# Moving the copies of k's first parts one unit earlier in SyncE's order

### What is the reference?

```python
# layer 0
xq, xkv = ada_ln(x, cond), ada_ln(ctx, cond)
x = x + attention(xq @ Wq + bq, xkv @ Wkv + bkv) @ Wp + bp
# block 1
x = x + gate_a * (self_attention(modulate(ln(x))) @ W_proj + b_proj)
x = x + cross_attention(ln(x), ln(ctx)) @ W_cproj + b_cproj
x = x + gate_m * (gelu(modulate(ln(x)) @ W_mlp1 + b_mlp1) @ W_mlp2 + b_mlp2)
# each attention, per head of 8 channels
softmax(q @ k.T / sqrt(8)) @ v
```

### Which lines change?

In SP's loop the copies of the three first parts of k stood in tick 4g - 4, ahead of q's first parts of the next group (tick 4(g+1) - 8, the same tick). They now stand in tick 4g - 5, ahead of the maxima of that tick. No other engine's program is touched.

```diff
@@ -395,7 +395,7 @@
                 g = attention(front(tick, -6))
                 if g is not None:
                     move_parts(g, 1, True)
-                g = attention(front(tick, -4))
+                g = attention(front(tick, -5))
                 if g is not None:
                     move_parts(g, 1, False)
                 g = attention(front(tick, -8))
```

### What did one profiled run look like?

The page is one execution under the profiler, slowest core; times in us unless marked ns, Lnnn a source line. Parts: engine busy times, 40 slices in busy tenths (PEclk is TensorE's granted clock), DMA queues, the critical chain, the costliest instruction groups (busy, mean ns, idle before and its releaser), DMA issues.

```text
span 286.4 us, 10162 instructions
## 1 busy us (share of the span) xinstructions
PE 245.7 (86%) x3817; PEld 172.0 (60%) x3817; DVE 223.8 (78%) x460; ACT 207.7 (73%) x371; POOL 140.9 (49%) x312
## 2 busy tenths in 40 slices
PE   1837759989989889898989999899898798987995
PEld 1524534766666656566766667667576565555875
DVE  6887875998979879698899998989988877223423
ACT  5318166788877868779788787887878678799840
POOL 8460723644636246363693856748268153441400
PEclk9985997999999999999999999999999999999999
DMA  6075974443535535443242432434224200000112
GB/s 206 8 191 154 218 169 129 123 115 97 146 112 138 136 86 137 110 125 93 76 116 76 125 86 61 114 103 110 76 60 116 58 5 7 3 2 0 37 54 59
DMA packets 34224, 27.45 MB, mean 96 GB/s; under 512 B 4904, under 2 KB 33920, under 8 KB 34176
## 3 DMA queue, kind: packets, MB, share of 16 engines
q1 hardware_dynamic: 32678, 25.54, 34.5%
q10 hardware_dynamic: 1498, 1.26, 1.6%
HBM read 6.46 MB, written 1.06 MB: 26 GB/s over the span
## 4 chain that ended last, share of the span: by engine, by line
PE 51%; DVE 15%; ACT 11%; issue 9%; POOL 8%; DMA 4%; SPq 1%; DVEq 0%; POOLq 0%; ACTq 0%
PE all_ps L548 12%; PE all_ps L483 8%; ACT probs L761 6%; PE score_ps L509 5%; PE keyed_ps L534 5%; PE all_ps L584 4%; DVE neg_max L958 4%; PE all_ps L595 4%; DVE normed L926 3%; PE all_ps L492 3%; POOL rstd L1141 2%; PE all_ps L473 2%; POOL parts L1177 2%; PE all_ps L564 2%; PE all_ps L569 2%
## 5 line engine op out<-in xcount | busy, mean ns | idle before, releaser
L958 DVE TENSOR_REDUCE neg_max<-score_ps 128x8 f32<-128x1024 f32 x96 | 117.3, 1222 | 14.8 <-PE score_ps L509 13.5
L761 ACT ACTIVATE probs<-keyed_ps 128x1024 f32<-128x1024 f32 x96 | 98.3, 1024 | 21.8 <-PE keyed_ps L534 16.6
L548 PE MATMUL all_ps<-probs,values 128*32 128x128 f32 x1536 | 55.5, 278 | 0.4
L548 PEld LDWEIGHTS all_ps<-probs,values 128*32 128x32 f32 x1536 | 38.4, 110 | 18.7 <-issue 9.8
L534 PE MATMUL keyed_ps<-stack_q,stack_k 64*128 64x128 bf16 x768 | 37.9, 217 | 12.6 <-ACT probs L761 10.6
L509 PE MATMUL score_ps<-stack_k,stack_q 62*128 62x128 bf16 x768 | 38.4, 220 | 5.2 <-DVE neg_max L958 2.2
L1157 POOL CAST max_parts<-neg_max 128x16 bf16<-128x16 f32 x48 | 10.1, 210 | 61.1 <-DVE neg_max L958 60.5
L534 PEld LDWEIGHTS keyed_ps<-stack_q,stack_k 64*128 64x128 bf16 x768 | 23.5, 94 | 23.4 <-ACT probs L761 18.0
L509 PEld LDWEIGHTS score_ps<-stack_k,stack_q 62*128 62x128 bf16 x768 | 24.0, 95 | 15.8 <-issue 9.0
L483 PE MATMUL all_ps<-normed_t,w_qk 128*128 128x512 f32 x48 | 30.1, 721 | 0.0
L1172 POOL CAST parts<-rest 128x512 bf16<-128x512 f32 x23 | 14.1, 611 | 28.3 <-DVE rest L950 28.3
(11 more groups left out here) (115 smaller groups left out, 415.3 us busy)
## 6 DMA issues: line engine op xcount, KB each, us to landing
stack_q<-parts SPq DMA_DIRECT2D x72, 128.0 KB, 2.7
stack_k<-parts SPq DMA_DIRECT2D x66, 128.0 KB, 2.8
gate<-gate_d SPq DMA_DIRECT2D x16, 128.0 KB, 3.2
stack_q<-max_rows SPq DMA_DIRECT2D x96, 4.0 KB
xs<-in_x_dram SPq DMA_DIRECT2D x4, 256.0 KB, 3.0
cs<-in_ctx_dram SPq DMA_DIRECT2D x4, 256.0 KB, 3.5
out_dram<-xs SPq DMA_DIRECT2D x8, 128.0 KB, 1.8
stack_k<-parts ACTq DMA_DIRECT2D x6, 128.0 KB, 2.8
```

Source lines behind the costliest of these rows:

```text
L548: mm = pe.matmul(ps[QUAD * a:QUAD * (a + 1), c * T:(c + 1) * T], values[:, u // PER % STACKS, u % PER * PAIRS + CP * c + a, 2 * e:2 * e + ...
L761: act.activation(probs[:, n % 3, :], keyed_ps[:, :, :].rearrange("t e n -> t (e n)"), ACT.Exp, scale=float(D) ** -0.5).then_inc(probs_read ...
L958: dve.tensor_reduce(neg_max[:, u % 2, :, CP * c:CP * (c + 1)], score_ps[:, :, :].rearrange("t e (a k) -> t e a k", k=T), AX.X, ALU.max, ne ...
```

### How long did it take before?

| | |
|---|---|
| time, median of 3 runs | 286.58 us (285.09 to 288.61) |
| profiled execution: its own time | 288.46 us |
| profiled execution: span | 286.4 us |
| PE (matmul) busy | 245.7 us, 86% |
| DVE (VectorE) busy | 223.8 us, 78% |
| ACT (ScalarE) busy | 207.7 us, 73% |
| POOL (GpSimd) busy | 140.9 us, 49% |
| mean DMA rate | 96 GB/s |
| k's parts into `stack_k` by SP | 66 copies of 128 KB |
| q's parts into `stack_q` by SP | 72 copies of 128 KB |
| rows of maxima into `stack_q` by SP | 96 copies of 4 KB |

### Faster or slower?

The kernel now needs 1.1% less time.

With the change the kernel takes 283.99 us (median of 20 runs, 282.47 to 286.74) against 287.37 us before (20 runs beside it): a ratio of 0.9885, 95% interval 0.9862 to 0.9907.

What follows compares the result with a forecast made beforehand. The steady middle was taken as TensorE, VectorE and ScalarE handing work to each other, with nothing waiting for the moved copies. The terms summed to 0 to -0.6 us, giving 286.3 us, range 284.7 to 288.2 us.

Steps and rivals of the forecast that it cites:

- nothing waits for these copies but 0.6 us once: Matmuls reading the stacks: over the whole run they sat idle for k's parts once, 0.6 us.
- The term of the sum: k's copies, issued earlier, gain over a microsecond of slack, worth at most the one 0.6 us wait: 0 to -0.6 us.
- k's copies land 0.7 us ahead of the scores: Before the change: k's three copies in place at about 155.4 us, 0.7 us before the group's first scores at 156.02 us.
- it would be issued 1.5 us later and still land in time: Second pair of maxima: issued some 1.5 us later, landing at 154.8 us, 1.4 us before the keyed scores.
- The danger named on the other side: Delayed pair of maxima landing in 5.4 us, 1.2 us late, over 11 groups: 13 us, 299.8 us; slower by over 2%: 0.03.
- the freed issue time would lengthen SP's wait ahead of the q parts: SP already waited 3.2 us ahead of the q parts at 155.72 us; freed issue time only lengthens that wait.
- The range: Whole kernel: 284.7 to 288.2 us, most of it the spread of the runs before, 285.09 to 288.61 us.

Runs made afterwards that it cites:

- the first list: k's first parts one unit earlier only in groups 2, 3, 4, 5 and 11, against the kernel before: 285.16 us against 287.25 us, ratio 0.9897.

### Why was the prediction wrong?

A group is four batches of one attention layer, 12 groups (0 to 11) in all. The main cause of the 3.4 us: at the start of groups 2 to 5 and 11, and of group 1 in three of the four traces with k in the old place, the scores had been waiting for the landing of k's first parts, and with the copies issued a unit earlier these waits vanish or shrink to at most 0.7 us. With the copies moved in groups 1 to 5 and 11 alone the kernel took 283.56 us against 286.68 us before, and with them moved in the other five alone 286.82 us. The gaps between VectorE's reductions at groups 2 to 5 and 11 add up to 9.01 us before and to 6.65 and 6.08 us in two profiles after; at groups 6 to 10 they stay at 6.0 us. Group 1's part, some 0.6 to 1.3 us, is read from the traces of the experiments, where the starts are alike.

- That nothing waits for these copies but 0.6 us once was the step that failed. The number was one line of the idle list of `stack_k`, the wait of group 11 under the name of the DMA. Waits of 0.40, 0.90 and 0.79 us at groups 3, 4 and 5, and a short one of 0.15 us at group 2, have the same cause, a landing 0.09 us ahead of the start, but the profile put the three long ones down to "issue". In the idle list they lie within a line of 15.1 us that counts weight loads too; the list of waits of before has them by themselves, `PE score_ps L509 <- issue: 2.1, 3, 0.9` (us, times, longest). They were passed over. The term of the sum was -0.6 us at most; PE's waits in the profile of before were 2.8 us (0.15 + 0.40 + 0.90 + 0.79 + 0.57), without group 1's, and the kernel gained 3.4 us.
- That k's copies land 0.7 us ahead of the scores was read from one group, a steady one in the middle, and taken for all eleven. In that group they landed 1.0 us ahead; the 0.7 us came of counting the landing time from the end of the last issue, where the profile counts it from its start. In groups 2 to 5 and 11 the margin was 0.09 us, which is a wait. The last copy of groups 4 and 11 took 4.3 and 3.8 us to land where the median of 2.8 us was reckoned with, and in group 5 SP issued the copies 4.45 us ahead of the scores (121.21 - 116.76), against 5.36 us in the group that was read.
- Of the two pairs of copies that bring the maxima into `stack_q`, the second now stands behind k's copies. That it would be issued 1.5 us later and still land in time was right: it was issued from 151.06 to 152.43 us, and the keyed scores (L534, the matmuls that subtract the maxima) ran at 155.22 us without a wait. The danger named on the other side, a pair 1.2 us late in all eleven groups, did not come: in neither profile of the changed kernel did a keyed score wait for a pair that stands behind the moved copies.
- That the freed issue time would lengthen SP's wait ahead of the q parts was wrong in sign, and harmless. No issue time was freed there: the same copies still stand ahead of the q parts, in another order, and end at 152.43 us where they ended at 152.55 us. The wait went from 3.17 us to 2.25 us (154.68 - 152.43), as this group came 1.03 us earlier.
- The range was drawn from the spread of runs around no change. The time of 283.99 us lies 0.7 us below its end, as the missing term would have it.

### What carries over to other kernels?

A wait for a DMA can stand in a profile as "issue" or as a plain late start: where a copy feeds a periodic stage, compare its landing with the first use in every period, not in one steady period, and look for starts that follow a landing by the same tenth of a microsecond. The idle list's line for a copy can be far too small, 0.6 us here against waits of 2.8 us. When only some periods wait, applying the change to those alone and then to the rest alone tells the cause, if the list of those that wait is right: the first list here was read from one trace, in which a late start hid the wait of group 1.

### What did the runs show of the hardware?

Copies of one size that SP issued landed after very different times: 2.3 us to 5.5 us from issue for 128 KB in the first profile of the changed kernel, and in that of before 4.3 us and 2.6 us for the third copy of two neighbouring groups. The main page of the Trainium skill (Trainium Kernel Development and Optimization, Quick Reference, Key Constraints) says that DMAs issued from the queues of SP, ACT and POOL all run on the same 16 DMA engines and interleave. The spread of 2.3 to 5.5 us is compatible with that, but no run here shows which transfers were in the way.

A wait can be followed by a lower clock, and then costs more than itself. In the run in which the gate copies were made later, PE waited 1.23 us for maxima, stood idle from 96 to 97 us and was busy 0.84 and 0.54 us in the two microseconds that follow; then the granted clock fell from 1.00 to 0.50, the 1.2 GHz level, until about 102.5 us. The stretches of that trace, 1 us each (busy time and count of PE, weight loads, DVE, ACT and POOL, then the granted clock, the DMA share and GB/s):

```profile
96.00:97.00 1.00, 0.00 (x0) 0.00 (x0) 1.00 (x1) 0.05 (x1) 0.21 (x1) 1.00 0.04 8
97.00:98.00 1.00, 0.84 (x13) 0.71 (x13) 0.20 (x1) 0.41 (x1) 0.00 (x0) 1.00 0.31 87
98.00:99.00 1.00, 0.54 (x14) 0.33 (x14) 0.87 (x4) 0.62 (x1) 0.00 (x0) 1.00 0.25 69
99.00:100.00 1.00, 1.00 (x13) 0.62 (x8) 0.62 (x1) 0.89 (x1) 0.00 (x0) 0.56 0.50 129
100.00:101.00 1.00, 1.00 (x2) 0.23 (x1) 0.60 (x1) 0.14 (x1) 0.25 (x2) 0.50 0.45 114
...
103.00:104.00 1.00, 1.00 (x24) 0.90 (x21) 0.57 (x1) 0.73 (x2) 0.92 (x2) 1.00 0.51 135
```

The two projection matmuls that began at 99.27 us took 2.07 us there, and 1.02 to 1.13 us in the other traces at this place. So in this run a wait of 1.23 us for maxima was followed by about another microsecond of loss in these two matmuls alone. The waits of 1.93 and 2.92 us in the start of the two profiles, before and after, were followed by the same 0.50, from about 43.5 to 46.9 us. But not every such wait is: after a wait for k of 1.28 us at group 2, with the copies moved in groups 1 and 6 to 10 alone, and after one of 1.29 us at group 4, with them moved in groups 6 to 10 alone, the clock stayed at 1.00. PE was busy 1.00 in each of the four microseconds from 66 to 70 us behind the first, and 0.74, 1.00 and 1.00 from 101 to 104 us behind the second.
